# One transfer for the first layer's inputs, second biases beside the expert weights, W1's parts on ScalarE and VectorE, idle products at the start

## The chip, the cores and the metric

One core of one Trainium2 chip. A NeuronCore has TensorE (matrix products, results in PSUM), VectorE, ScalarE and GpSimd, which work on SBUF and PSUM, and queues that start DMA transfers: here SyncE's, ScalarE's and GpSimd's. Each engine runs its own list of instructions in order and waits for the others by semaphores. The metric is the device time of one execution in microseconds (us); three runs of the kernel before gave a median of 467.51 us (467.04 to 467.95).

## The reference

x is 128 graphs of 128 nodes with 128 features, adj is 128 matrices of 128x128, all float32. Two layers follow each other, each with a normalization over the features (mean 0, variance 1, eps 1e-5) and a residual:

```
z  = layernorm(x);  h = layernorm(z) * gamma + beta
x1 = x + z + relu((adj @ h) @ W_rel + b_rel + h @ W_root)          # graph layer
xf = layernorm(x1);  gates = xf @ Wg + bg;  the two largest of 8 gates choose two experts a, b
out = x1 + sum over e in (a, b) of (gelu(xf @ W1[e] + b1[e]) @ W2[e] + b2[e])
```

W1 is 8x128x256, W2 8x256x128, b1 8x256, b2 8x128. The experts' outputs are summed without a weight, so a pair of experts has one summed second bias, b2[a] + b2[b]. There are 28 pairs.

## The kernel before

**Graph stage.** 32 units of 4 graphs, software-pipelined by hand: each engine has a loop over n (line 621 on ScalarE, `slot` from line 1062 on VectorE, line 1340 on TensorE), and iteration n works on units n, n-1, n-2 and n-3. For a unit VectorE takes the statistics of x (line 714), ScalarE two square roots (536, 537), VectorE a reciprocal (721) and the coefficients bias and kappa (727, 729), and ScalarE writes the normalized gz (550). TensorE transposes adj (1211) and z (1219), ScalarE copies both out (aT 572, zT 566). TensorE makes the products with W_rel and the gates' weights (1230), which VectorE copies out (gates 706, pr 707), the product with W_root (1238) and adj's (1245); ScalarE applies relu (581), TensorE turns it back (1255), VectorE forms the row (737). Every second slot VectorE also chooses the two experts of a pair of units in 12 small steps (`top2`, from slot 5), and TensorE and VectorE count where each row goes (`mark`, `ranks_of_own`, `positions`). GpSimd then scatters the rows to DRAM, sorted by pair of experts (line 511).

**Start.** ScalarE's queue issues seven small transfers (lines 526 to 532): W_rel, W_root, gamma, beta, Wg, b_rel and bg. SyncE's issues x of unit 0, a table (`tab`: identity, triangle and constants), adj of unit 0, then the following units. `setup` and `fold_weights` on VectorE (lines 671 to 686), at the end of slot 0, derive the constants: a centering matrix, copies of the identity and of the triangle, W_rel and W_root scaled by gamma. TensorE folds Wg and beta in (lines 1334 to 1339) and VectorE takes the results out at the end of slot 1 (`fold_constants`, 688). The first square root loads ScalarE's function table. TensorE waits for all eight steps of setup and four constants before the products of unit 0 (lines 1224, 1225).

**Experts' weights.** W1, W2 and b1 of all experts lie in the tile `experts`, 514 numbers a partition for each. GpSimd splits W1 into a high part in float32r and a remainder (lines 491 to 494, tile `w1_hl`), and then builds all 28 pair sums of the second biases (lines 496 to 502, tile `b2_pair`).

**Expert stage.** 92 chunks, 64 wide ones of 256 rows and 28 narrow ones of 128; one pair of experts for each. The order is wide, wide, narrow after the first 18 and narrow alone at the end. For a chunk SyncE's queue copies the first expert's weights within SBUF (`weights`, line 430), ScalarE copies the second expert's (line 589: 596 for W1's parts, 598 for the rest), VectorE normalizes the rows (1015), TensorE transposes them (1288), ScalarE and VectorE take out a high and a low part (606, 1049; a narrow chunk one copy, 1046), TensorE multiplies with W1 (1311, narrow 1306), ScalarE applies gelu (616), TensorE multiplies with W2 (1325). `chunk_rest` (1019) builds xb, the row plus the mean kept with it plus the pair's second bias, for which VectorE loads the pair's number from a table into a register (`numbers_of`, 1035); `finish` (1052) adds xb to the product, and GpSimd scatters the result (520). Weight buffers are four deep: a buffer is free once TensorE's second product of its chunk is done (lines 432, 591).

## Time and profile before

| | |
|---|---|
| median of 3 runs | 467.51 us |
| profiled execution | 468.97 us, of which the span is 466.8 us |
| TensorE, VectorE, ScalarE, GpSimd busy | 442.4, 334.8, 358.2, 296.7 us |
| graph stage | to about 180 us |
| expert stage | from about 181 us, its last scatter at 460.06 us |

Busy time is the time in which an engine executes something; a share near 100% says that the engine has no pauses, not that it is at its peak. The timeline has the start and the length of each instruction or run of like instructions, and in brackets how long the engine had been idle before it and what ended that. Line numbers are those of the kernel before.

### The profile page before, as it was taken

To read this page: it belongs to the slowest core of one execution; us is meant where nothing else is said; L and a number is where in the kernel's file an instruction comes from. 1 tells how busy PE (TensorE), PEld (TensorE's weight loads), DVE (VectorE), ACT (ScalarE), POOL (GpSimd) and SP (SyncE) were. 2 spreads that over 40 slices of the span, in tenths; PEclk is the share of its full clock that TensorE was granted. 3 is DMA by queue.
4 is the path that set the end of the run, shared out by engine and by line. 5 is a ranking of instruction groups with operands and counts; after the bars stand their busy time and mean duration, and the time that the engine had idled before them with its cause. 6 is when DMAs were issued, how large, how long until landed. Compare 5 with 4: busy or idle time off the path is not lost.

```text
span 466.8 us, 13075 instructions
## 1 busy us (share of the span) xinstructions
PE 442.4 (95%) x3750; PEld 419.3 (90%) x3750; DVE 334.8 (72%) x1389; ACT 358.2 (77%) x977; POOL 296.7 (64%) x303
## 2 busy tenths in 40 slices
PE   3989999999999989999999999999999999999992
PEld 3778888888888878999999999999999999999992
DVE  3799999999999988879665565565565565565551
ACT  3678877787888786967768788788788788788771
POOL 0753777777777676367777777565565565665663
PEclk9999999999999999999999999999999999999998
DMA  8954666676555363366556556565556565565530
GB/s 236 297 118 136 215 190 206 215 218 190 150 172 151 95 220 108 116 196 215 184 193 214 202 186 220 192 200 189 189 198 201 184 201 196 176 197 190 176 133 2
DMA packets 89366, 84.84 MB, mean 182 GB/s; under 512 B 13176, under 2 KB 73218, under 8 KB 89296
## 3 DMA queue, kind: packets, MB, share of 16 engines
q1 hardware_dynamic: 79200, 66.80, 46.0%
q0 software_dynamic: 9088, 17.07, 10.4%
q8 instruction: 31, 0.51, 0.5%
q14 instruction: 39, 0.32, 0.2%
q10 hardware_dynamic: 1008, 0.14, 0.2%
HBM read 30.53 MB, written 22.66 MB: 114 GB/s over the span
## 4 chain that ended last, share of the span: by engine, by line
PE 67%; DVE 27%; issue 3%; ACT 1%; DMA 1%; POOL 0%; POOLq 0%; DVEq 0%; ACTq 0%
PE bank L1325 29%; PE bank L1311 19%; DVE row L737 6%; PE bank L1306 5%; PE bank L1288 4%; DVE pr L707 4%; PE bank L1230 4%; DVE st L714 3%; DVE st L745 2%; PE bank L1211 2%; DVE kappa L729 1%; PE bank L1266 1%; DVE onehot L881 1%; DVE row L752 1%; PE bank L1255 1%
## 5 line engine op out<-in xcount | busy, mean ns | idle before, releaser
L520 POOL DMA_INDIRECT out_rows<-x_adj,out_ids x156 | 155.6, 997 | 87.5 <-DVE x_adj L1058 45.4
L616 ACT ACTIVATE gT<-bank,wbuf 128x256 f32<-128x256 f32 (+1 forms) x368 | 132.3, 442 | 53.0 <-PE bank L1311 33.7
L511 POOL DMA_INDIRECT rows_by_group<-row,pos x128 | 125.7, 982 | 62.7 <-issue 39.5
L1325 PE MATMUL bank<-wbuf,gT 128*128 128x128 f32 x1248 | 154.5, 275 | 0.7 <-ACT gT L616 0.6
L1325 PEld LDWEIGHTS bank<-wbuf,gT 128*128 128x128 f32 x1248 | 146.8, 192 | 1.3 <-ACT gT L616 0.9
L1311 PE MATMUL bank<-xsT,w1buf 128*128 128x256 f32 x768 | 106.1, 287 | 0.4 <-issue 0.4
L1311 PEld LDWEIGHTS bank<-xsT,w1buf 128*128 128x128 f32 x768 | 94.6, 188 | 0.7 <-issue 0.6
L1049 DVE TENSOR_TENSOR xsT<-bank,xsT 128x256 fp32r<-128x256 f32 x64 | 27.1, 423 | 84.3 <-ACT xsT L606 84.3
L550 ACT ACTIVATE gz<-x_adj,bias,rstd 128x128 f32<-128x128 f32 x128 | 52.4, 481 | 0.0
L1015 DVE TENSOR_SCALAR xs<-rows 128x128 f32<-128x128 f32 x156 | 49.3, 359 | 0.8 <-issue 0.8
L1030 DVE SCALAR_TENSOR_TENSOR xb<-rows,b_pair 128x128 f32<-128x128 f32 x156 | 48.8, 347 | 0.0
L1255 PEld LDWEIGHTS bank<-w_back,cT 128*128 128x128 f32 x256 | 34.3, 190 | 14.3 <-issue 14.3
L598 ACT ACTIVATE wbuf<-experts 128x258 f32 (+1 forms) x92 | 45.8, 498 | 0.0
L1058 DVE TENSOR_TENSOR x_adj<-bank,xb 128x256 f32<-128x256 f32 (+1 forms) x92 | 35.3, 383 | 11.4 <-issue 5.8
L596 ACT ACTIVATE w1buf<-w_hl 128x512 fp32r x64 | 41.3, 645 | 0.0
L737 DVE SCALAR_TENSOR_TENSOR row<-gz,kappa,bank 128x136 f32<-128x136 f32 x128 | 39.2, 347 | 1.7 <-PE bank L1255 1.7
L1230 PE MATMUL bank<-w_prod,zT 128*128 128x136 f32 x256 | 36.3, 286 | 0.1
L1245 PE MATMUL bank<-aT,pr 128*128 128x128 f32 x256 | 34.0, 276 | 2.0 <-DVE pr L707 2.0
L1255 PE MATMUL bank<-w_back,cT 128*128 128x136 f32 x256 | 34.9, 280 | 0.0
L1230 PEld LDWEIGHTS bank<-w_prod,zT 128*128 128x128 f32 x256 | 32.8, 195 | 0.9 <-ACT zT L566 0.6
L1238 PE MATMUL bank<-zT,w_root 128*128 128x512 f32 x64 | 33.4, 604 | 0.0
L1245 PEld LDWEIGHTS bank<-aT,pr 128*128 128x128 f32 x256 | 31.1, 192 | 2.5 <-issue 2.5
(145 smaller groups left out, 598.2 us busy)
## 6 DMA issues: line engine op xcount, KB each, us to landing
w1buf<-w_hl SPq DMA_DIRECT2D x64, 256.0 KB
rows<-rows_by_group SPq DMA_DIRECT2D x64, 132.0 KB
wbuf<-experts SPq DMA_DIRECT2D x64, 129.0 KB
x_adj<-in_x SPq DMA_DIRECT2D x32, 256.0 KB, 3.4
x_adj<-in_adj SPq DMA_DIRECT2D x32, 256.0 KB, 3.8
wbuf<-experts SPq DMA_DIRECT2D x28, 257.0 KB
rows_by_group<-pad_rows SPq DMA_DIRECT2D x14, 264.0 KB
out_rows<-x_adj,out_ids POOLq DMA_INDIRECT x156, 2.4
```

What stands on the lines that cost most here:

```text
L511: pool.indirect_dma_start(rows_dram, bass.IndirectOffsetOnAxis(ap=pos[:, pair % 4, g:g + 1], axis=0), row[:, r, b, E:E + ROW], None).then_ ...
L520: pool.indirect_dma_start(out, bass.IndirectOffsetOnAxis(ap=out_ids[:, c % IDBUFS, j:j + 1], axis=0), ob[:, m, j], None, bounds_check=TOKE ...
L550: last = act.activation(gz[:, n % 4, b, E:GW], xin[:, n % LOADS, b], ACT.Identity, bias=bias[:, n % 4, b:b + 1], scale=rstd1[:, n % 4, 1, ...
L616: last = act.activation(gT[:, t, s, h, 0:size], ps_h[t][s][:, h, 0:size], ACT.Gelu, bias=wbuf[:, m, s, PACK - HT + h:PACK - HT + h + 1])
L737: last = dve.scalar_tensor_tensor(row[:, n % ROWS_DEEP, b, 0:GW], gz[:, n % 4, b], kappa[:, n % 4, b:b + 1], ps_x[:, b // 2, b % 2], ALU.m ...
L1015: last = dve.tensor_scalar(xs[:, t, j], rows[:, m, j, 0:P], rows[:, m, j, MEAN:MEAN + 1], rows[:, m, j, RSTD:RSTD + 1], ALU.subtract, ALU. ...
L1030: last = dve.scalar_tensor_tensor(xb[:, c % BUFS, j], rows[:, m, j, 0:P], rows[:, m, j, MID:MID + 1], b2_pair[:, bass.ds(g, 1)].rearrange( ...
L1230: last = pe.matmul(ps_p[:, b // 2, b % 2], zT[:, n % 2, b], w_prod[:, :], start=True, stop=True)
L1245: last = pe.matmul(ps_c[:, b], pr[:, n % 2, b], aT[:, n % 2, b], start=False, stop=b == UB - 1, skip_group_check=True)
L1255: last = pe.matmul(ps_x[:, b // 2, b % 2], cT[:, n % 2, b], w_back[:, :], start=True, stop=True)
L1311: last = pe.matmul(ps_h[t][s][:, h], w1buf[:, m, s, w, h * P:(h + 1) * P].bitcast(F32R), xsT[:, t, v], start=w + v == 0, stop=w == 1)
L1325: last = pe.matmul(ps_y[t][:, j], gT[:, t, s, h, j * P:(j + 1) * P], wbuf[:, m, s, HID + h * P:HID + (h + 1) * P], start=s + h == 0, stop= ...
```

## The change

- One array `first_layer` (128x403) holds the identity, Wg, bg (repeated for all partitions), gamma, beta, b_rel, W_rel and W_root. One transfer on ScalarE's queue brings it in. The table loses its identity and is loaded behind the second unit; the token numbers stand between x and adj of unit 2.
- `setup` and `fold_weights` become three functions: `fold_weights` (centering, beta, W_rel) now ahead of the reciprocal in slot 0, `fold_root` at the end of slot 0, `rank_tables` at the end of slot 1. TensorE waits for each where it is used: the products of unit 0 for three steps and one constant.
- ScalarE takes a square root of a constant first, and in the first iterations copies adj's transposes at other places. TensorE multiplies a tile of ones 16 times (512 columns, bfloat16) before anything else, and runs the products of unit 0 ahead of adj's transposes of unit 1; the product that starts the ranks moves to n = 4.
- W1's parts are made in four pieces of two experts (128x512): the high part by ScalarE, two pieces in each of its iterations 3 and 4, the remainder by VectorE, two in each of slots 4 and 5. GpSimd does neither this nor the pair sums.
- `experts` has 128 more numbers for each expert, the second bias, which thus travel with both experts' weights. `b2_of` sums them per chunk on VectorE, which loads no pair number any more. Both users of `weights` wait for that sum as well before they overwrite a buffer.

```diff
-PACK = HID + HT * P + HT
+PACK = HID + HT * P + HT + P
+B1, B2 = HID + HT * P, HID + HT * P + HT
...
+WARM = 16
...
-            load(0, lambda: sp.dma_start(tab[:, :], table).then_inc(s_tab, 16))
-            for n in range(1, LOADS):
-                load(n)
-            sp.dma_start(tok_ids[:, :], ids).then_inc(s_ids_in, 16)
+            load(0)
+            load(1)
+            sp.dma_start(tab[:, :], table).then_inc(s_tab, 16)
+            load(2, lambda: sp.dma_start(tok_ids[:, :], ids).then_inc(s_ids_in, 16))
+            load(3)
...
                 if c >= BUFS:
                     sp.wait_ge(s_y, c + 1 - BUFS)
+                    sp.wait_ge(s_b2sum, c + 1 - BUFS)
...
-            pool.wait_ge(s_w1, 16)
-            pool.tensor_copy(w1_hl[:, :, 0], experts[:, :, 0:HID]).then_inc(s_b2, 1)
-            pool.wait_ge(s_b2, 1)
-            pool.tensor_tensor(w1_hl[:, :, 1], experts[:, :, 0:HID], w1_hl[:, :, 0].bitcast(F32), ALU.subtract)\
-                .then_inc(s_b2, 1)
-            pool.wait_ge(s_b2_in, 16)
-            g = 0
-            for a in range(E - 1):
...
+            act.dma_start(first_in[:, :], first).then_inc(s_first, 16)
...
+            def w1_high(i):
+                if i == 0:
+                    act.wait_ge(s_w1, 16)
+                e = slice(PIECE * i, PIECE * (i + 1))
+                act.activation(w1_hl[:, e, 0], experts[:, e, 0:HID], ACT.Copy).then_inc(s_high, 1)
...
             act.wait_ge(s_ready, 4)
+            act.activation(sqrt_warm[:, :], eps1[:, :], ACT.Sqrt)
             for n in range(UNITS + 1):
                 if n >= 1:
                     normed(n - 1)
+                if n == 2:
+                    adj_transposed(1)
...
-                if n < UNITS:
+                if n == 1:
+                    adj_transposed(0)
+                if 2 <= n < UNITS:
                     adj_transposed(n)
+                if n in (3, 4):
+                    w1_high(2 * n - 6)
+                    w1_high(2 * n - 5)
...
+            def fold_weights():
+                dve.wait_ge(s_first, 16)
+                dve.tensor_scalar(center[:, :], ident, -1.0 / P, None, ALU.add).then_inc(s_setup, 1)
+                dve.tensor_copy(bet_mat[:, :], bet.to_broadcast([P, P])).then_inc(s_setup, 1)
+                dve.tensor_scalar(w_prod[:, E:GW], w_in[:, 0], gam, None, ALU.mult).then_inc(s_setup, 1)
...
+            def w1_low(i):
+                dve.wait_ge(s_high, i + 1)
+                e = slice(PIECE * i, PIECE * (i + 1))
+                dve.tensor_tensor(w1_hl[:, e, 1], experts[:, e, 0:HID], w1_hl[:, e, 0].bitcast(F32), ALU.subtract)\
+                    .then_inc(s_low, 1)
...
-            def numbers_of(c):
-                if c == EARLY:
-                    dve.wait_ge(s_tbm, 32)
-                numbers[c] = values(mybir.EngineType.DVE, c, slice(3, 4, 1), NG - 1)
+            def b2_of(c):
+                m = c % BUFS
+                dve.wait_ge(s_w[m], first_weights_in(c))
+                dve.wait_ge(s_w2, c + 1)
+                if c >= 2:
+                    dve.wait_ge(s_xb, c - 1)
+                dve.tensor_tensor(b2_sum[:, c % 2], wbuf[:, m, 0, B2:PACK], wbuf[:, m, 1, B2:PACK], ALU.add)\
+                    .then_inc(s_b2sum, 1)
...
-            pe.wait_ge(s_tab, 16)
+            pe.wait_ge(s_ready, 1)
+            for _ in range(WARM):
+                pe.matmul(bank7[:, 0], ones[:, :], ones[:, None, :].to_broadcast([P, UB, P]), start=True, stop=True)
+            pe.wait_ge(s_first, 16)
             adj_transposes(0)
-            pe.wait_ge(s_ready, 6)
-            pe.wait_ge(s_setup, 6)
-            pe.matmul(ps_r, ones_row[:, :], base_row[:, :, :], start=True, stop=False, skip_group_check=True)
...
+                if n == 1:
+                    products(0)
                 if n < UNITS:
                     adj_transposes(n)
-                products(n - 1)
+                if n >= 2:
+                    products(n - 1)
```

## Rows read from the trace of the kernel before

**Rows 1.** Stretches: length, each engine busy (instructions), granted clock, DMA share, GB/s.

```profile
5.00:10.00 5.00, 2.89 (x9) 2.01 (x10) 2.40 (x14) 4.19 (x10) 0.00 (x0) 1.00 0.98 277
50.00:100.00 50.00, 48.59 (x405) 43.01 (x406) 47.35 (x222) 40.44 (x117) 38.02 (x39) 1.00 0.69 212
230.00:300.00 70.00, 70.00 (x619) 70.00 (x619) 41.40 (x149) 55.65 (x149) 52.52 (x53) 1.00 0.61 202
```

**Rows 2.** Timeline of the start: start us, length us, engine, line, operation, idle before.

```profile
4.07 0.76 DVE L714 BATCH_NORM_STATS2 st<-x_adj 128x6 f32<-128x256 f32 x2 [4.07 <-DMA x_adj<-in_x]
...
4.91 1.28 ACT L536 ACT_TABLE_LOAD   x1 [4.91 <-DVE st L714]
...
6.28 1.09 PE L1211 MATMUL bank<-tab,x_adj 128*128 128x128 f32 x4 [6.28 <-DMA x_adj<-in_adj]
...
7.90 1.63 ACT L550 ACTIVATE gz<-x_adj,bias,rstd 128x128 f32<-128x128 f32 x4
...
10.51 1.09 PE L1219 MATMUL bank<-tab,gz 128*128 128x128 f32 x4
...
12.38 2.15 PE L1230 MATMUL bank<-w_prod,zT 128*128 128x136 f32 x8
...
14.57 0.19 DVE L706 COPY gz<-bank 128x32 f32<-128x32 f32 x1 [3.38 <-PE bank L1230]
...
15.86 0.60 PE L1219 MATMUL bank<-tab,gz 128*128 128x128 f32 x4
```

**Rows 3.** DMA issues: transfer, queue, count, size, us from issue to landing.

```profile
tab<-in_shape_table SPq DMA_DIRECT2D x1, 233.5 KB, 3.6
```

**Rows 4.** Timeline of slots 2 to 6: VectorE, TensorE and GpSimd.

```profile
16.87 4.18 POOL L493 TENSOR_TENSOR w_hl<-experts,w_hl 128x2048 fp32r<-128x2048 f32 x1
...
16.91 4.16 DVE L729 SCALAR_TENSOR_TENSOR kappa<-rstd,std 128x4 f32<-128x4 f32 x1
...
17.62 1.09 PE L1230 MATMUL bank<-w_prod,zT 128*128 128x136 f32 x8
...
21.00 0.18 DVE L706 COPY gz<-bank 128x32 f32<-128x32 f32 x1
21.02 8.62 POOL L499 TENSOR_TENSOR b_pair<-b2b 128x896 f32<-128x896 f32 x7
...
23.50 1.20 PE L1230 MATMUL bank<-w_prod,zT 128*128 128x136 f32 x8
...
27.53 0.18 DVE L706 COPY gz<-bank 128x32 f32<-128x32 f32 x1
...
31.42 0.19 DVE L706 COPY gz<-bank 128x32 f32<-128x32 f32 x1 [0.32 <-PE bank L1230]
...
36.26 0.18 DVE L706 COPY gz<-bank 128x32 f32<-128x32 f32 x1
```

**Rows 5.** Groups by shape (busy us, mean ns), and the xb line (shortest, median, longest ns).

```profile
L596 ACT ACTIVATE w1buf<-w_hl 128x512 fp32r x64 | 41.3, 645 | 0.0
...
L598 ACT ACTIVATE wbuf<-experts 128x258 f32 x64 | 27.6, 431 | 0.0
...
L707 DVE TENSOR_TENSOR pr<-bank,const_rel 128x512 f32<-128x512 f32 x32 | 21.8, 680 | 0.0
...
L598 ACT ACTIVATE wbuf<-experts 128x514 f32 x28 | 18.2, 649 | 0.0
...
L1030 DVE SCALAR_TENSOR_TENSOR xb<-rows,b_pair x156: 337/346/407, 192.2 to 455.8; 128x128 f32<-128x128 f32 x156
```

**Rows 6.** Timeline of ScalarE's gelus: one round of chunks, and one near the end.

```profile
299.81 1.14 ACT L616 ACTIVATE gT<-bank,wbuf 128x128 f32<-128x128 f32 x4 [0.23 <-PE bank L1306]
...
303.24 1.57 ACT L616 ACTIVATE gT<-bank,wbuf 128x256 f32<-128x256 f32 x4 [1.08 <-PE bank L1311]
...
308.54 1.14 ACT L616 ACTIVATE gT<-bank,wbuf 128x128 f32<-128x128 f32 x4 [0.23 <-PE bank L1306]
...
454.72 1.19 ACT L616 ACTIVATE gT<-bank,wbuf 128x128 f32<-128x128 f32 x4 [0.24 <-issue]
```

More of the change, by code:

```diff
@@ L80 @@
 T_COLS = T_ROW + CJ + 1
+F_IDENT = 0
+F_WG = F_IDENT + P
+F_BG = F_WG + E
+F_GAM = F_BG + E
+F_BET = F_GAM + 1
+F_BREL = F_BET + 1
+F_W = F_BREL + 1
+F_COLS = F_W + 2 * P
+WARM = 16
 NARROW_SLICES = [slice(EARLY + 2, EARLY + 2 + 3 * (LATE_WIDE // 2), 3), slice(CHUNKS - NARROW + LATE_WIDE // 2, CHUNKS)]
@@ L119, in constants, with first_layer @@
     return t, ids, pad
+def first_layer(Wg, bg, gamma, beta, b_rel, W_rel, W_root):
+    columns = [np.eye(P), Wg, np.tile(bg, (P, 1)), gamma[:, None], beta[:, None], b_rel[:, None], W_rel, W_root]
+    return np.concatenate([np.asarray(v, np.float32) for v in columns], axis=1)
 def xs_bank(c):
@@ L139, in scattered, with build @@
     return 16 * sum(tiles(i) for i in range(c % OUTBUFS, c, OUTBUFS))
-def build(nc, x, adj, W_rel, b_rel, W_root, gamma, beta, Wg, bg, W1, b1, W2, b2, table, ids, pad, out):
+def build(nc, x, adj, W1, b1, W2, b2, first, table, ids, pad, out):
     rows_dram = nc.dram_tensor("rows_by_group", [NG * REGION, ROW], F32, kind="Internal").ap()
@@ L1005, in drops @@
                 dve.wait_ge(s_rep, 5)
-            numbers = {}
             def chunk_normed(c):
@@ L1021, in chunk_rest @@
                 m, nt, i = c % ROWBUFS, tiles(c), c % IDBUFS
-                (g,) = numbers[c]
                 if c < EARLY:
@@ L1097, in slot @@
                     chunk_normed(0)
+                if n == 0:
+                    fold_weights()
                 if n < UNITS:
@@ L1111, in slot @@
                     means2(n - 3)
+                if n in (4, 5):
+                    w1_low(2 * n - 8)
+                    w1_low(2 * n - 7)
                 some(1)
@@ L1117, in slot @@
                 if n == 0:
-                    setup()
-                    fold_weights()
+                    fold_root()
                 if n == 1:
                     fold_constants()
+                    rank_tables()
             early = early_table()
@@ L1344, in _ @@
                     back(n - 3)
+                if n == 4:
+                    pe.wait_ge(s_ready, 6)
+                    pe.wait_ge(s_setup, SETUP)
+                    pe.matmul(ps_r, ones_row[:, :], base_row[:, :, :], start=True, stop=False, skip_group_check=True)
                 z_transposes(n - 1)
@@ L1397 @@
     named = [(n, _np.ascontiguousarray(inputs[n])) for n in INPUTS]
+    named.append(("first_layer", first_layer(*[_np.asarray(inputs[n]) for n in FIRST])))
     named += list(zip(["shape_table", "token_ids", "padding_rows"], constants()))
```

109 lines of the change are left out of this document (43 added, 66 removed).

## The prediction

> **What bounds the kernel now.** I read the table by stretches first, then the timeline of the start, then the groups by shape. In the graph stage (50 to 100 us) TensorE has 48.59 of 50 us and VectorE 47.35, so the two share the bound. In the expert stage (230 to 300 us) TensorE has 70.00 of 70 us, while VectorE has 41.40 and ScalarE 55.65 [rows 1]. So work that the change adds to or takes from the expert stage is free as long as TensorE stays back to back, and only three places can move the end: the start, the first graph slots, and the few chunks where ScalarE is as tight as TensorE.
>
> The start is a chain, not a busy engine. x of unit 0 lands at 4.07; ScalarE then loads its table for 1.28 us (4.91), has gz of unit 0 from 7.90 to 9.53, and TensorE only begins the products of unit 0 at 12.38 and needs 2.15 us for them; VectorE copies them at 14.57 [rows 2]. The same four transposes take 1.09 us at 6.28 and 0.60 us at 15.86 [rows 2]: TensorE ran at the lower of its two levels (1.2 GHz) to about 15 us. The granted clock column of 5 to 10 us reads 1.00 [rows 1], so here the durations tell the level and the column does not.
>
> I call slot k the stretch that begins with VectorE's copy of the gates of unit k-2. Slots 2 to 6 begin at 14.57, 21.00, 27.53, 31.42 and 36.26 [rows 2, 4]: lengths 6.43, 6.53, 3.89 and 4.84. The first two are long because of GpSimd. Its subtraction of W1's parts runs 16.87 to 21.05, and a VectorE instruction on 4 elements (kappa) that began at 16.91 ends with it, after 4.16 us; the products of unit 1 had been done at 18.71. Then GpSimd builds the 28 bias pairs for 8.62 us from 21.02, and the products of unit 2 (23.50 to 24.70) are fetched at 27.53 only [rows 4]. So 2.3 and 2.8 us, 5.1 us in all, are VectorE held beside GpSimd.
>
> **The change, part by part.** All against the profiled execution: 468.97 us, of which 466.8 are span and 2.2 lie around it; the median of the runs is 467.51.
>
> *Start, statistics.* The square-root table is loaded by a dummy before x lands: 1.28 us off the chain. ScalarE also runs the normalization of unit 0 ahead of the copy of its adjacency transposes: about 0.6 us more. From x at 4.1: statistics to 4.85, two stds to 5.4, reciprocal and bias to 5.9, gz 5.9 to 7.5 instead of 7.90 to 9.53: 2.0 us earlier. VectorE now has fold_weights between; it waits for the joined transfer. This is 206 KB, issued first on ScalarE's queue; the table of 233.5 KB took 3.6 us [rows 3], so I take 4.3 us after the start, as early as the statistics. If it took as long as the adjacency did (6.28, [rows 2]) the reciprocal would be 0.9 to 1.5 us late; that is the upper end.
>
> *Start, TensorE.* Sixteen products of 512 columns begin once GpSimd has filled their operand, its first instruction: I take 1.1 us. The 512-column product is in no row; at the low level 512 columns take 0.43 us, so all sixteen end at 8.0 if the level never rises, and at about 6.9 if it rises as far behind their start as it rose behind the z transposes of the trace, from which TensorE worked on without a pause of note (10.51 to about 15.3, before 15.86 [rows 2]). Adjacency 0 should land near 5.2 (the 233.5 KB table no longer stands ahead of it). I take: transposes of adjacency to 7.4, the three folding products to 8.0, z transposes 8.0 to 8.5, ScalarE's copy to 9.1, products of unit 0 at 9.2 and, at the high level, 1.1 us long as at 17.62 [rows 4]. Products(0) wait for one folded constant only, and stand ahead of the adjacency transposes of unit 1. VectorE copies at 10.3 instead of 14.57: 4.3 us gained. With the sixteen at the low level throughout it is 11.8 to 12.3: 2.5 gained.
>
> *GpSimd's casts and pairs gone.* Slots 2 and 3 lose the two holds. Slot 2 has no product for the way back (no unit is that far): 4.2 us, slot 3 as a plain one, 4.6, between the 3.89 and 4.84 measured for slots 4 and 5. Sum 8.8 where 12.96 stood: 4.2 us gained. What is late next there is ScalarE's own round of copies, and that is in the 4.2 and 4.6.
>
> *W1's parts on ScalarE and VectorE.* Four ScalarE copies of 128x512, at 0.645 us each [rows 5], two at the end of slots 3 and 4: 1.3 us a slot. Four VectorE subtractions of 128x512 with two inputs, 0.68 us by the pr group [rows 5], two in slots 4 and 5: 1.35 us a slot. Nothing hides them, as the next unit's normalization and copies are queued behind them on the same engine. But ScalarE's pieces and VectorE's of one slot run beside each other. Slot 4 becomes 3.9 + 1.5 = 5.4, slot 5 4.84 + 1.35 = 6.2: 11.6 where 8.73 stood, so 2.9 lost. Bounds: 0 if slack takes them all, 5.3 (four times 0.645 and four times 0.68) if none overlaps. The low parts' readers (SP's weights and ScalarE's wait ahead of experts_of(0)) come 100 us later.
>
> Slot 6 then begins at 10.3 + 4.2 + 4.6 + 5.4 + 6.2 = 30.7 instead of 36.26: 5.6 us earlier. The later graph slots are the same instructions; GpSimd's first scatters also come 5.6 us earlier and keep their distance. The transfers of the first units keep their order within SP's queue but for the table and the token numbers, which stand two loads later; both are first read after slot 1. At 277 GB/s [rows 1] the 233.5 KB are 0.8 us.
>
> *Second biases with the weights.* ScalarE's weight copies grow by 128 elements: from 0.431 (258 elements) to 0.649 (514) is 0.85 ns an element [rows 5], so 0.109 us each, 10.0 us over 92. In the pattern wide, wide, narrow (one round is 299.81 to 308.54, 8.73 us) ScalarE waits 1.08 us for TensorE's products and 0.23 us more ahead of the narrow chunk [rows 6]; three times 0.109 fits in. Only at the last narrow chunks is there but 0.24 us ahead of a gelu [rows 6], and in the change-over from stage to stage ScalarE's copies stand ahead of TensorE's next chunk. I count four copies there, 0.4 us. On VectorE 92 sums of 128x128 come in, between 0.17 and 0.35 us each (the small copies of 0.18 to 0.19 [rows 2, 4] and the xb group, 0.346 [rows 5]), I take 0.25, less the loads of a register that go; 23 us at most over a stage where it has 28.6 us free in 70 [rows 1]: nothing. The added waits for the sum (SP's and ScalarE's weights, three chunks on) look at a sum which VectorE issues before TensorE's last reader of that buffer is done; behind SP's wait are queued the row loads, eight buffers deep. The weight transfers grow by 64 KB a chunk: 6 MB in 265 us on queues that are half busy, nothing.
>
> VectorE's new sum reads two tensors of SBUF while GpSimd scatters. The xb group does so too, 156 times, and its longest took 0.407 us against a median of 0.346 [rows 5]: nothing held it. The Trainium skill ("SBUF — State Buffer", section "Who interferes with whom") says that a VectorE instruction with two inputs in SBUF contends with a GpSimd instruction that reads SBUF, through a shared port that one of them holds for a whole instruction. By the row the sums cost nothing; by the rule each could be held for a scatter.
>
> **The sum.** 4.3 + 4.2 - 2.9 = 5.6 at the start, less 0.4 behind: 5.2 us. 468.97 becomes 463.8 for a profiled execution, and 467.51 becomes 462.3 for the median.
>
> **The rivals.**
> *A. The start gives less:* TensorE is still at the low level when it is wanted, or the joined transfer is late. For: in the trace it rose only when transposes and products had run without a pause for some time. Against: the idle products leave no pause at all. Gain 2.5 instead of 4.3: 464.1. Chance 17%.
> *B. The pieces of W1 do not overlap:* 5.3 instead of 2.9 lost: 464.7. For: ScalarE and VectorE wait for each other in each unit (std, reciprocal, gz). Chance 10%.
> *C. Slower: ScalarE becomes the bound of the expert stage.* Place: the longer weight copy stands ahead of the xT copy and the gelus of the chunk. Price: up to 10.0 us. It decides once over half of it (5.6 of 10.0) is on the path; in full, 467.5 - 5.6 + 10.0 = 471.9. Against: the 1.08 us of waiting in each round [rows 6]. For: at the narrow ones there is 0.23. Chance 9%.
> *D. The pieces hide in slack:* 467.5 - 8.5 + 0.4 = 459.4. Chance 9%.
> *E. VectorE's sums are each held for one scatter.* A scatter is 52.52/53 = 0.99 us [rows 1]; that hold and 0.25 us for the sum, on 41.40/24 = 1.7 us a chunk give 2.95 where TensorE's round gives 2.91 (8.73/3): 92 times 0.04, 3.7 us: 466.0. The rule is the skill's page named above. The xb group speaks against it: 1%.
> *F. It does not do what it says:* the early gain is eaten where the graph stage hands over (rows still being scattered, the early table), and no change is left: 467.5, 4%.
>
> My forecast has the other 50%, with 460.9 to 463.6 as its own range. The range 459.4 to 466.0 takes in A, B and D. A measurement of this kernel tells 0.2% (0.9 us) from no change. Faster: 50 + 17 + 10 + 9 + 1, less 2 for A and B together with more of the price behind than I count, 85%. Same: those 2 and F, 6%. Slower: C, 9%.
>
> **What would show it.** Right: the copy of unit 0's gates near 10.3; four transposes at 0.60 us from the first; no VectorE instruction of 4 elements over 0.7 us; slots 2 and 3 under 4.7 us, slots 4 and 5 near 5.4 and 6.2; slot 6 near 30.7; the same distance from there to the first expert chunk; TensorE 70 of 70 us in the expert stage and ScalarE's waits before gelu shorter by 0.1 us a chunk. Wrong: transposes of 1.09 us after 7 us; a wait of VectorE for the joined transfer; pauses of TensorE ahead of the gelu's products after 230 us.

## The result, and the profile after

The changed kernel takes 465.05 us (median of six runs, 464.95 to 465.28), the kernel before in the same series 467.46 us (466.85 to 467.95). The ratio is 0.995, with a 95% interval of 0.9937 to 0.9963: 2.4 us faster. The forecast was 462.3 us, 5.2 us faster. The direction was right and the range held the time, but less than half of the gain came (2.4 of 5.2).

The profiled execution of after is 465.08 us long, of which 463.2 are span. First the engines on its page (busy time, share of the span, instructions):

```profile
PE 442.8 (96%) x3766; PEld 418.3 (90%) x3766; DVE 340.1 (73%) x1485; ACT 368.0 (79%) x982; POOL 279.2 (60%) x294
```

TensorE is busy for 96% of the span, so not much is left that any edit could win without taking work from it. The stretches of after, with the columns of [rows 1]:

```profile
50.00:100.00 50.00, 48.31 (x406) 42.77 (x405) 47.40 (x223) 40.26 (x117) 37.79 (x39) 1.00 0.71 211
220.00:300.00 80.00, 80.00 (x708) 80.00 (x707) 50.33 (x203) 65.40 (x169) 58.32 (x60) 1.00 0.68 221
```

Both steady stages are as they were in [rows 1]: TensorE and VectorE share the bound of the graph stage, and TensorE has 80.00 of 80 us in the expert stage, though VectorE and ScalarE do more there. So the shortfall must lie at the start, between the stages, or in what the gain was counted against. The timeline of after (start us, length us, engine, line, operation, idle before), of the start, of slots 2 to 6, of the last gates copy of the graph stage (slot 33), and of two chunks in the expert stage:

```profile
1.01 5.11 PE L1354 MATMUL bank<-ones 128*128 128x512 bf16 x16 [1.01 <-POOL ones L499]
...
4.71 0.77 DVE L725 BATCH_NORM_STATS2 st<-x_adj 128x6 f32<-128x256 f32 x2 [4.71 <-DMA x_adj<-in_x]
...
5.95 0.60 PE L1230 MATMUL bank<-first_in,x_adj 128*128 128x128 f32 x4
...
6.47 1.65 ACT L546 ACTIVATE gz<-x_adj,bias,rstd 128x128 f32<-128x128 f32 x4 [0.47 <-DVE bias L738]
...
9.61 1.17 PE L1249 MATMUL bank<-w_prod,zT 128*128 128x136 f32 x8 [0.78 <-DVE base_row L694]
...
10.81 0.19 DVE L717 COPY gz<-bank 128x32 f32<-128x32 f32 x1 [0.95 <-PE bank L1249]
...
14.80 0.19 DVE L717 COPY gz<-bank 128x32 f32<-128x32 f32 x1 [1.51 <-PE bank L1249]
...
19.40 0.19 DVE L717 COPY gz<-bank 128x32 f32<-128x32 f32 x1 [0.64 <-PE bank L1249]
...
23.52 1.29 DVE L772 TENSOR_TENSOR w_hl<-experts,w_hl 128x512 fp32r<-128x512 f32 x2
...
25.05 1.14 ACT L583 ACTIVATE w_hl<-experts 128x512 fp32r<-128x512 f32 x2
25.16 0.19 DVE L717 COPY gz<-bank 128x32 f32<-128x32 f32 x1 [0.35 <-PE bank L1249]
...
31.75 0.18 DVE L717 COPY gz<-bank 128x32 f32<-128x32 f32 x1
...
174.62 0.18 DVE L717 COPY gz<-bank 128x32 f32<-128x32 f32 x1
...
205.23 0.16 DVE L1036 COPY out_ids<-rows 128x2 uint32<-128x2 uint32 x1
205.30 0.63 DVE L1043 SCALAR_TENSOR_TENSOR xb<-rows,b_sum 128x128 f32<-128x128 f32 x2
...
230.79 0.42 DVE L1075 TENSOR_TENSOR x_adj<-bank,xb 128x256 f32<-128x256 f32 x1
```

The reader is to compare three things with the rows of before. The four adjacency transposes take 0.60 us (5.95), where they took 1.09 in [rows 2]; the products of unit 0 take 1.17 instead of 2.15 (their bracket names VectorE's base_row, but by the program they wait for zT, whose copy ended at 9.46); the gates of unit 0 are copied at 10.81 instead of 14.57. Slots 2 and 3 begin at 10.81 and 14.80 and last 3.99 and 4.60 us, where [rows 2, 4] have 6.43 and 6.53. Slots 4 and 5 last 5.76 and 6.59, where [rows 4] have 3.89 and 4.84. Slot 6 begins at 31.75; in [rows 4] it began at 36.26. That is 4.5 us earlier, yet the median fell by 2.4 only. The experiments had to find the other 2.1.

### The profile page after: what moved, and what is told of

Read it like the earlier page. It is cut to its first block, busy times and chain, and to the rows that moved or that the text cites. A ratio compares the mean times of both kernels' runs of the same rounds, so it can differ in the third digit from the quotient of the medians.

```text
span 463.2 us, 13362 instructions
## 1 busy us (share of the span) xinstructions
PE 442.8 (96%) x3766; PEld 418.3 (90%) x3766; DVE 340.1 (73%) x1485; ACT 368.0 (79%) x982; POOL 279.2 (60%) x294
## 3 DMA queue, kind: packets, MB, share of 16 engines
q0 software_dynamic: 9088, 17.07, 11.6%
## 4 chain that ended last, share of the span: by engine, by line
PE 61%; DVE 27%; issue 4%; ACT 3%; POOL 1%; DMA 1%; POOLq 0%; ACTq 0%; DVEq 0%
PE bank L1347 26%; PE bank L1333 17%; DVE row L748 5%; PE bank L1328 4%; PE bank L1310 3%; PE bank L1249 3%; DVE pr L718 3%; DVE st L725 3%; DVE st L756 2%; PE bank L1230 1%; ACT gz L546 1%; PE bank L1267 1%; POOL out_rows L522 1%; PE bank L1288 1%; DVE onehot L896 1%
## 5 line engine op out<-in xcount | busy, mean ns | idle before, releaser
L522 POOL DMA_INDIRECT out_rows<-x_adj,out_ids x156 | 153.1, 981 | 90.4 <-issue 45.7
L601 ACT ACTIVATE wbuf<-experts 128x386 f32 (+1 forms) x92 | 55.7, 605 | 0.0
L1043 DVE SCALAR_TENSOR_TENSOR xb<-rows,b_sum 128x128 f32<-128x128 f32 x156 | 48.6, 345 | 0.1
L1249 PE MATMUL bank<-w_prod,zT 128*128 128x136 f32 x256 | 35.1, 280 | 0.8 <-DVE base_row L694 0.8
L1310 PE MATMUL bank<-first_in,xs 128*128 128x128 f32 x156 | 32.2, 274 | 0.2 <-DVE xsT L1066 0.2
```

Of the source, the lines that this page charges most:

```text
L522: pool.indirect_dma_start(out, bass.IndirectOffsetOnAxis(ap=out_ids[:, c % IDBUFS, j:j + 1], axis=0), ob[:, m, j], None, bounds_check=TOKE ...
L601: act.activation(wbuf[:, m, 1, skip:PACK], experts[:, bass.ds(e, 1), skip:PACK].rearrange("p o c -> p (o c)"), ACT.Copy)\
L1043: last = dve.scalar_tensor_tensor(xb[:, c % BUFS, j], rows[:, m, j, 0:P], rows[:, m, j, MID:MID + 1], b2_sum[:, c % 2], ALU.add, ALU.add)
L1249: last = pe.matmul(ps_p[:, b // 2, b % 2], zT[:, n % 2, b], w_prod[:, :], start=True, stop=True)
```

## The experiments

All times below are medians of timed runs, with the ratio to the kernel before of the same series (median 467.3 to 467.5) and its 95% interval. "Slot k" is as in the prediction. "The distance behind the graphs" is the time from VectorE's gates copy of slot 33, the last one, to the start of the instruction with which VectorE writes the output rows of chunk 12 (174.62 and 230.79 above: 56.17); it is read from each profiled execution. A profiled execution is a single one: it can lie up to 2.4 us from the median of its kernel, and where this bears on a reading, the text says so.

### Was the profiled execution of before an ordinary one?

**The kernel before once more,** nothing edited, with a profile of its own.

> The kernel before once more, unchanged, with a profile of its own. Theory 1: the profiled execution on which the forecast rests (span 466.8, 468.97 us) was a long one; most executions are 467.5, so this profile should show a span of 465.3 to 465.9 and the difference lies in single stalls at the start or the hand-over between the stages. Rival: the span is 466.8 again, and the kernel after has something outside its span that the kernel before has not.

467.44 us, ratio 0.9999 (0.9988 to 1.0009); its profiled execution was 467.56 us, span 465.5, where the one that the prediction read was 468.97, span 466.8. Its timeline of the products of unit 0 and of slots 2 to 6:

```profile
12.39 1.69 PE L1230 MATMUL bank<-w_prod,zT 128*128 128x136 f32 x8
...
14.12 0.19 DVE L706 COPY gz<-bank 128x32 f32<-128x32 f32 x1 [2.73 <-PE bank L1230]
...
16.81 1.89 POOL L491 CAST w_hl<-experts 128x2048 fp32r<-128x2048 f32 x1 [15.46 <-DMA experts<-in_L_ffn_W]
17.87 0.19 DVE L706 COPY gz<-bank 128x32 f32<-128x32 f32 x1 [1.26 <-PE bank L1230]
18.79 4.17 POOL L493 TENSOR_TENSOR w_hl<-experts,w_hl 128x2048 fp32r<-128x2048 f32 x1
...
21.53 1.46 DVE L727 SCALAR_TENSOR_TENSOR bias<-st,rstd 128x4 f32<-128x4 f32 x1
22.98 2.05 DVE L752 COPY row<-st 128x4 f32<-128x4 f32 x1
24.94 0.18 DVE L706 COPY gz<-bank 128x32 f32<-128x32 f32 x1
29.53 0.18 DVE L706 COPY gz<-bank 128x32 f32<-128x32 f32 x1
34.55 0.19 DVE L706 COPY gz<-bank 128x32 f32<-128x32 f32 x1
```

The bracket on the cast tells that W1 landed at 16.81. In the first execution it landed 1.9 us earlier, so GpSimd's subtraction began at 16.87 [rows 4], and VectorE's kappa was caught at its very start and held for 4.16 us. Here VectorE reached its held instruction (bias, 4 elements) only at 21.53, 2.7 us into the subtraction, and it took 1.46 us; a copy of 4 elements beside the pairs took 2.05 more. Slots 2 to 5 are 3.75, 7.07, 4.59 and 5.02 us long instead of 6.43, 6.53, 3.89 and 4.84, and slot 6 begins at 34.55, 1.7 us ahead of [rows 4]. Of these 1.7, 0.45 stand ahead of slot 2: the products of unit 0 began at 12.39 in both executions, but took 1.69 us here and 2.15 there, so TensorE rose to its high level sooner. The other 1.26 us are the holds. This execution is near the median (467.56 against 467.44), and the one that the prediction read is 1.5 us above it; how often each course comes is not known, as only these two were profiled. Against this one the change has slot 6 only 2.8 us earlier.

The Trainium skill ("SBUF — State Buffer", section "Who interferes with whom") states that GpSimd shares one pair of SBUF ports with VectorE, that this pair is an exclusive lock, and that the order of issue decides who blocks. The holds agree: each ends with the subtraction (16.91 + 4.16 against 16.87 + 4.18; 21.53 + 1.46 against 18.79 + 4.17).

**W1's transfer issued later in the kernel before** (behind the loads of the fifth unit instead of ahead of them), no instruction added or removed:

```diff
-            sp.dma_start(experts[:, :, 0:HID], W1...).then_inc(s_w1, 16)
             load(LOADS)
+            sp.dma_start(experts[:, :, 0:HID], W1...).then_inc(s_w1, 16)
```

> The kernel before with W1's transfer issued behind unit 4's x and adj instead of ahead of them. Theory: GpSimd's hold moves one slot on and meets another part of VectorE's work; the total moves by up to 1.5 us either way with no instruction added (466 to 469), and the profile shows slots 2 and 3 short and 4 and 5 long. Rival: the hold costs its 5 us wherever it falls: 467.4 within 0.3.

469.15 us, ratio 1.0038 (1.0025 to 1.0051): 1.7 us slower from the order of the transfers alone. It was expected between 466 and 469, with slots 2 and 3 short. Its profiled execution is 470.67 us, 1.5 above its median, and W1 lands at 19.60 there:

```profile
21.58 4.17 POOL L493 TENSOR_TENSOR w_hl<-experts,w_hl 128x2048 fp32r<-128x2048 f32 x1
22.13 3.64 DVE L727 SCALAR_TENSOR_TENSOR bias<-st,rstd 128x4 f32<-128x4 f32 x1
```

The subtraction begins 0.55 us ahead of the bias and holds it for 3.64; slot 3 is 9.26 us long, and slot 6 begins at 37.74. So the cost of GpSimd's work on the kernel before is no fixed number: it goes with which short instruction of VectorE meets the subtraction, and when.

**GpSimd's pairs left out of the kernel before** (their buffer is zeroed; the second biases are left out of the result):

```diff
+            pool.memset(b2_pair[:, :, :], 0.0).then_inc(s_ready, 1)
-            for a in range(E - 1):
-                last = pool.tensor_tensor(b2_pair[:, g:g + n], ...)
```

> The kernel before without GpSimd's build of the 28 pairs of second biases (a tile of zeros, filled by GpSimd before x lands, stands in; the second bias is left out). Theory: the build of 8.7 us holds VectorE for 1.5 to 2.8 us in the slot that it meets: 465.0 to 466.0. Rival: the hold hides in VectorE's waits for TensorE, or only W1's subtraction holds: 467.3.

465.79 us, ratio 0.9961 (0.9948 to 0.9975): 1.65 us. The pairs were worth this, not the 2.8 us that the prediction read for them in [rows 4]. The profiled execution (467.65 us, 1.9 above its median) has W1 landing at 14.64, early as in [rows 4], and a bias held for 4.00 us; slots 2 to 5 are 6.25, 4.70, 4.72 and 4.84 us. So the pairs lengthen slot 3 by 1.83 (6.53 against 4.70), and [rows 4] gives 0.83 of that back in slot 4 (3.89 against 4.72).

### What do the idle products and the table's dummy bring?

**After without its 16 idle products** (`WARM = 16` becomes `WARM = 0`).

> The kernel after without the sixteen idle products. Theory: they pay about 2 us, since without them the transposes, the folding products and the products of unit 0 run at the lower level (the kernel before needed 2.15 us for the latter, this one 1.17) and TensorE rises only after them: gates of unit 0 copied near 12.5 instead of 10.8, 466.5 to 467. Rival: TensorE waits for ScalarE's gz (8.12) anyway, and the rest is made good in the first slots: 465.3.

468.29 us, ratio 1.0016 (1.0005 to 1.0027): 3.2 us above after, and slower than before; 466.5 to 467 was expected. The timeline:

```profile
10.15 2.15 PE L1249 MATMUL bank<-w_prod,zT 128*128 128x136 f32 x8 [0.78 <-ACT zT L562]
...
12.34 0.19 DVE L717 COPY gz<-bank 128x32 f32<-128x32 f32 x1 [2.40 <-PE bank L1249]
12.95 1.92 PE L1260 MATMUL bank<-zT,w_root 128*128 128x512 f32 x2
...
17.88 0.19 DVE L717 COPY gz<-bank 128x32 f32<-128x32 f32 x1 [3.06 <-PE bank L1249]
```

The gates come at 12.34, 1.5 us later, with products of 2.15 us as in [rows 2]. But TensorE is still at 1.2 GHz behind them (1.92 us for two products), and slot 2 takes 5.54 us instead of 3.99: another 1.6. With slot 6 at 34.85 instead of 31.75, these 3.1 us are the whole difference. I had counted the first half only (2.5 instead of 4.3 gained: 1.8).

**The idle products alone, on the kernel before:**

```diff
+            pe.wait_ge(s_ready, 1)
+            for _ in range(16):
+                pe.matmul(bank7[:, 0], ones[:, :], ones[:, None, :].to_broadcast([P, UB, P]), ...)
             pe.wait_ge(s_tab, 16)
```

> The kernel before with the sixteen idle products ahead of TensorE's first wait and nothing else. Theory: the start's chain gets 1.5 to 2 us shorter, but the first slots then meet GpSimd's hold of VectorE, which begins when W1 has landed, at the same time as before; so slot 6 begins only 0 to 1 us earlier: 466.5 to 467.4. Rival: the start's gain is carried through whole: 465.5.

466.68 us, ratio 0.9987 (0.9976 to 0.9998): 0.8 us only. Timeline, then one stretch with the columns of [rows 1]:

```profile
1.00 6.54 PE L1332 MATMUL bank<-ones 128*128 128x512 bf16 x16 [1.00 <-POOL ones L483]
7.38 0.60 PE L1211 MATMUL bank<-tab,x_adj 128*128 128x128 f32 x4
...
10.20 1.01 PE L1219 MATMUL bank<-tab,gz 128*128 128x128 f32 x4 [0.51 <-ACT gz L550]
11.99 2.03 PE L1230 MATMUL bank<-w_prod,zT 128*128 128x136 f32 x8
```

```profile
10.00:15.00 5.00, 4.80 (x21) 3.98 (x22) 1.79 (x10) 3.25 (x9) 0.00 (x0) 0.66 0.95 291
```

The transposes at 7.38 run at the high level (0.60 us, as at 15.86 in [rows 2]). Then TensorE has to wait for gz, and at 10.20 the same shape takes 1.01 us again, the products 2.03; the granted clock of 10 to 15 us is 0.66. The level was gained early and given back before the products of unit 0. In after the earlier table load and normalization bring z sooner, and the products are at the high level. So 3.2 us within the change and 0.8 alone: the idle products paid in full only with the earlier normalization. Their 0.8 us are not seen in this profile: it is a long execution (467.61, 0.9 above its median), its copy at 14.06 and slot 6 at 34.78 are those of the second profile of before (14.12 and 34.55). Nor does it show the rival that was expected, a gain at the start that GpSimd's hold takes back, for against that second profile there is no gain at the start; whether other executions have one stays open.

**After without the dummy that loads the square-root table** (`act.activation(sqrt_warm...)` removed).

> The kernel after without ScalarE's first dummy square root, so that the table is loaded when the first statistics are there. Theory: the load of 1.28 us is on the chain in full, gz of unit 0 from 7.75 instead of 6.47, and is kept to the end: 466.2 to 466.4. Rival: TensorE's or the transfers' pace is the bound of the start: 465.1.

468.09 us, ratio 1.0006 (0.9994 to 1.0017): 3.0 us above after, where 1.2 to 1.3 were expected. Timeline:

```profile
5.86 1.28 ACT L532 ACT_TABLE_LOAD   x1 [5.86 <-DVE st L724]
7.15 0.30 ACT L532 ACTIVATE std<-st,eps 128x4 f32<-128x4 f32 x1
...
8.11 1.65 ACT L546 ACTIVATE gz<-x_adj,bias,rstd 128x128 f32<-128x128 f32 x4 [0.47 <-DVE bias L737]
```

gz begins 1.64 us later (8.11 against 6.47), of which 0.3 is x itself landing later in this execution (5.01 against 4.71). The gates are copied at 12.45. By its profile (467.34) the last output row is 2.3 us later, of which 0.5 arise between chunks 40 and 45, which I cannot explain. The runs lie between 466.58 and 469.01, and the rest of the 3.0 us of the median is open. The Trainium skill ("ScalarE: Activation LUTs", section "What ACT_TABLE_LOAD costs") gives 1283 ns for the load and some 1380 ns more for a drain at each switch of tables. The load agrees. But it begins 0.09 us after the end of VectorE's statistics (5.77), for which the square root waits, and the square root starts 0.01 us after its end (5.86 + 1.28), so no drain is seen here on either side, and the measurement decides.

### Who should compute W1's parts, and when?

**W1's parts on GpSimd again,** all else as in after:

```diff
+            pool.wait_ge(s_w1, 16)
+            pool.tensor_copy(w1_hl[:, :, 0], experts[:, :, 0:HID]).then_inc(s_high, 1)
+            pool.wait_ge(s_high, 1)
+            pool.tensor_tensor(w1_hl[:, :, 1], ..., ALU.subtract).then_inc(s_low, PIECES)
-                    w1_high(2 * n - 6)
-                    w1_high(2 * n - 5)
-                    w1_low(2 * n - 8)
-                    w1_low(2 * n - 7)
```

> The kernel after, with W1's parts made by GpSimd again as before (one copy, one subtraction). Theory 1: the pieces cost 3.6 us in slots 4 and 5 (12.35 us where the kernel before had 8.73), and GpSimd's two instructions hold VectorE for about 2.5 us in slot 3: 463.7 to 464.5, a little faster than the 465.05 of the kernel after. Rival: holds of 4 us as the subtraction lasts, and the slots 4 and 5 do not get shorter by more than 2: 466.5 to 467.

464.41 us, ratio 0.9932 (0.9919 to 0.9946): 0.6 us faster than after, as expected. Timeline:

```profile
16.85 4.18 POOL L509 TENSOR_TENSOR w_hl<-experts,w_hl 128x2048 fp32r<-128x2048 f32 x1 [0.16 <-POOL w_hl L507]
...
18.60 2.45 DVE L741 SCALAR_TENSOR_TENSOR bias<-st,rstd 128x4 f32<-128x4 f32 x1
...
21.11 0.18 DVE L720 COPY gz<-bank 128x32 f32<-128x32 f32 x1
...
25.73 0.19 DVE L720 COPY gz<-bank 128x32 f32<-128x32 f32 x1 [1.04 <-PE bank L1249]
...
30.58 0.18 DVE L720 COPY gz<-bank 128x32 f32<-128x32 f32 x1
```

The hold is still there, 2.45 us at 18.60, and slot 3 is 6.17 us where after has 4.60: it costs 1.6. But slots 4 and 5 are plain ones here: 4.62 and 4.85, together 9.47. In after they are 12.35, so the pieces cost 2.9 us. At slot 6 this part of the change loses 1.2 us (30.58 against 31.75) in these two executions. The last graph slots and the first chunks take 0.5 of that back: the last output row is 0.63 us earlier than in after, which is what the medians say.

**The same with the joined transfer on SP's queue behind x** (this edit is shown below, where it stands alone).

> The kernel after with W1's parts on GpSimd and the joined transfer behind x of unit 0. Theory: 464.4 less 0.4, 464.0. Rival: the hold moves against the slots as the start moves, as in the kernel before, and gives another value, 463.5 to 465.5.

466.60 us, ratio 0.9973 (0.996 to 0.9987), with single runs from 464.6 to 469.0, wider than any other kernel here; 464.0 was expected, or 463.5 to 465.5. The profiled execution, the longest of the runs, shows the bad case:

```profile
18.40 4.17 POOL L509 TENSOR_TENSOR w_hl<-experts,w_hl 128x2048 fp32r<-128x2048 f32 x1 [0.16 <-POOL w_hl L507]
18.48 4.11 DVE L739 SCALAR_TENSOR_TENSOR bias<-st,rstd 128x4 f32<-128x4 f32 x1
22.63 1.65 ACT L550 ACTIVATE gz<-x_adj,bias,rstd 128x128 f32<-128x128 f32 x4 [3.02 <-DVE bias L739]
...
27.79 2.02 PE L1247 MATMUL bank<-w_prod,zT 128*128 128x136 f32 x8
29.85 0.19 DVE L718 COPY gz<-bank 128x32 f32<-128x32 f32 x1 [3.62 <-PE bank L1247]
```

The subtraction started 0.08 us ahead of the bias and held it in full (4.11 us). ScalarE waited 3.02 us, TensorE ran dry, and its products fell back to 2.02 us. Slots 3 and 4 are 7.84 and 7.19 us, 15.03 together, where after's slot 3 and the plain slot 4 above make 9.22: a hold of 4.11 us cost 5.8. So GpSimd's version has the lower median in one placing and a bad one in the next; the pieces are the steadier choice.

**One piece a slot** instead of two: ScalarE's in slots 3 to 6, VectorE's in 4 to 7.

```diff
-                if n in (3, 4):
-                    w1_high(2 * n - 6)
-                    w1_high(2 * n - 5)
+                if n in (3, 4, 5, 6):
+                    w1_high((3, 4, 5, 6).index(n))
```

> The kernel after with W1's pieces one a slot: ScalarE's copies in iterations 3, 4, 5, 6 and VectorE's subtractions in slots 4, 5, 6, 7 instead of two each in 3, 4 and in 4, 5. Theory 1: the price of the pieces (2.9 us over the same two slots without them) is the part that no wait hides; with one a slot ScalarE's 0.58 us falls in its wait for the statistics and VectorE's first one in its wait for TensorE, three of VectorE's stay: 1.9 us, so 1.0 faster than the kernel after, 464.1. Rival: from slot 5 VectorE and TensorE are both full, each piece costs its 0.65 us wherever it stands: 465.0.

464.19 us, ratio 0.9932 (0.9917 to 0.9948): 0.9 us better than after, as expected (464.1). Slots 2 to 7 begin at 11.06, 15.05, 19.65, 24.90, 30.38 and 35.91, where after has 10.81, 14.80, 19.40, 25.16, 31.75 and 37.23: from slot 3 to slot 7 it is 1.6 us shorter. One piece still stands in slot 7, so the fair count ends at slot 8 (41.36 against 42.17): 1.06 us shorter. A single piece lies better beside the other work of a slot than a pair does.

**One piece a slot, a slot earlier** (ScalarE 2 to 5, VectorE 3 to 6).

> The same, one slot earlier: ScalarE's copies in iterations 2 to 5, VectorE's subtractions in slots 3 to 6. Theory 1: two of VectorE's pieces fall in slots 3 and 4, where it waited 0.64 and 0.35 us for TensorE's products, so 1.3 us of price is left: 463.5. Rival: W1 has not landed when ScalarE reaches its first copy (near 14.9; it landed at 14.9 and 16.8 in the two profiles of the kernel before), ScalarE waits, and the gain goes: 465 or over.

464.17 us, ratio 0.9931 (0.9914 to 0.9948). The same, where 463.5 was expected, so the slack of slot 3 is no greater: it became 5.12 us long, and TensorE waited for gz there (`16.92 0.66 PE L1236 MATMUL` stood behind 0.42 us of idle time ended by ScalarE's gz). That ScalarE's own round is the bound of the first slots is my reading of that wait.

### Does the joined transfer delay x?

**The joined transfer on SP's queue behind unit 0's x** instead of first on ScalarE's:

```diff
-            load(0)
+            load(0, lambda: sp.dma_start(first_in[:, :], first).then_inc(s_first, 16))
-            act.dma_start(first_in[:, :], first).then_inc(s_first, 16)
```

> The kernel after with the joined transfer issued on SyncE's queue between x and adj of unit 0 instead of on ScalarE's queue ahead of all. Theory: x of unit 0 landed at 4.71 where the kernel before had 4.07 because the 206 KB went out beside it; behind x it lands at 4.1 again, and the chain is 0.5 us shorter unless VectorE then waits for the joined transfer: 464.5. Rival: x's landing varies by itself or the joined transfer becomes the late one: 465.0 to 465.6.

464.68 us, ratio 0.9937 (0.9922 to 0.9951), 0.4 us better than after, inside the intervals. Timeline:

```profile
3.64 0.76 DVE L723 BATCH_NORM_STATS2 st<-x_adj 128x6 f32<-128x256 f32 x2 [3.64 <-DMA x_adj<-in_x]
...
6.35 1.65 ACT L544 ACTIVATE gz<-x_adj,bias,rstd 128x128 f32<-128x128 f32 x4 [1.43 <-DVE bias L736]
```

x lands at 3.64 instead of 4.71: the joined transfer beside it had cost 1.07 us. This is no chance of one execution: x landed at 3.62 to 3.71 in the four profiles with the joined transfer behind it, and at 4.61 to 5.01 in all nine with it beside x. But gz begins only 0.12 earlier, since VectorE's reciprocal stands behind the folding, and that behind the joined transfer, which lands at 5.45. One wait took the other's place. In this pair of profiles the last output row comes 0.12 us earlier too, so no more than the 0.4 us of the medians is shown for it, if that.

### What do the second biases cost in the expert stage?

**After without the sums** (`b2_of` and the waits on it removed, the sum's buffer zeroed once; the second biases are left out of the result, their transfer and their copy stay).

> The kernel after without the 92 sums of the second biases on VectorE (a tile of zeros stands in, so the second bias is left out); the weights still carry 128 numbers more. Theory 1: the sums are what costs 1.0 us between the first expert chunk and the twelfth, where VectorE also builds the late table: 464.1, and the distance of the first to the twelfth chunk as in the kernel before (37.5 us). Rival: ScalarE's longer copies are the cost: 465.0.

464.69 us, ratio 0.9936 (0.9922 to 0.9949): 0.4 us, between the two that were expected (464.1 and 465.0).

**The same, and the second biases not moved at all** (a chunk's pack is 514 numbers again).

> The kernel after with neither the sums nor the 128 further numbers (second bias left out). Theory 1: the copies add next to nothing, so this equals the kernel without sums, 464.0. Rival: if the copies were the cost it is 464.0 here while the kernel without sums stays at 465.0. A third way, TensorE's pace in the steady expert stage hangs on neither: then nothing moves after the twelfth chunk in either.

464.24 us, ratio 0.9932 (0.9918 to 0.9945): 0.8 us in all. The distance behind the graphs tells where: 54.98 in the first execution of before and 55.29 in the second, 56.17 in after, 55.14 without sums, 54.80 without the second biases at all. So before chunk 12 is out the sums cost 1.0 us and the second biases' transfer and ScalarE's longer copies 0.34 us. From there to the last row it is 224.76 and 224.74 us in the two of before, 224.54 in after, but 224.84 in both runs without sums. So after takes 0.3 of the 1.0 us back in the expert stage (its last row comes 0.70 us later than without sums, 455.33 against 454.63), and the time outside the span is 0.3 us shorter in after (1.9 against 2.2): that leaves the 0.4 us of the medians. The output rows of chunk 12 in the run without sums, and then the line of the sum (line, operation, count; shortest, median, longest ns) in after:

```profile
229.79 0.41 DVE L1075 TENSOR_TENSOR x_adj<-bank,xb 128x256 f32<-128x256 f32 x1
```

```profile
L1054 DVE TENSOR_TENSOR b_sum<-wbuf x92: 270/281/331, 186.0 to 451.3; 128x128 f32<-128x128 f32 x92
```

At least 54 of the 92 ran while a scatter was on. With a longest of 331 ns none was held by one.

**The sum later,** directly ahead of the work that reads it, to take it out of the way of the finish of an earlier chunk:

```diff
-                if c - 2 < CHUNKS:
-                    b2_of(c - 2)
                 finish(c - 4)
...
                 if c - 2 < CHUNKS:
+                    b2_of(c - 2)
                     chunk_rest(c - 2)
```

> The kernel after with VectorE's sum of a chunk directly ahead of its use (chunk_rest), behind finish and the steps of the late table, instead of ahead of finish. Theory 1: the 0.8 us that the sums cost are VectorE's load over the chunks 0 to 12, where it also builds the late table; TensorE waits there for VectorE's low part, so the place of the sum within the step does not matter: 465.0. Rival: the sum delays finish, which TensorE's next product waits for, and its place is the cost: 464.3.

465.98 us, ratio 0.9970 (0.9961 to 0.9979): 0.9 us slower than after. Neither expectation had that. Its timeline:

```profile
205.42 0.28 DVE L1054 TENSOR_TENSOR b_sum<-wbuf 128x128 f32<-128x128 f32 x1
205.62 0.16 DVE L1036 COPY out_ids<-rows 128x2 uint32<-128x2 uint32 x1
205.81 0.62 DVE L1043 SCALAR_TENSOR_TENSOR xb<-rows,b_sum 128x128 f32<-128x128 f32 x2
```

xb starts 0.19 us after the start of the copy ahead of it; in after it is 0.07 (205.23 and 205.30). The sum begins at 205.42 and lasts 0.28, and xb, which reads it, starts 0.11 us after its end. So the likely cause is that the sum's result is now too fresh: xb waits for it, 0.12 us a chunk, in each of the nine chunks that I read. The distance behind the graphs grew by 0.62 to 56.79, and from there to the last row it is 224.82, 0.28 more than in after: together the 0.9 us of the medians. No run separates the freshness from the sum's other effects at its new place.

### Put together

**One piece a slot early, the joined transfer behind x, and the sum late:**

> Three moves at once on the kernel after: pieces one a slot from iteration 2, the joined transfer behind x of unit 0, the sum behind finish. Theory 1: the first gives 1.6, the second 0.3, the third 0: 463.2. Rival, if W1 is late for the first piece: 464.7.

465.15 us, ratio 0.9957 (0.9942 to 0.9973), where 463.2 was expected: the sum's place eats what the other two bring.

**One piece a slot (3 to 6, 4 to 7) and the joined transfer behind x, the sum left where it is:**

> The kernel after with W1's pieces one a slot (from iteration 3) and the joined transfer behind x of unit 0. Theory: the two gains (0.9 and 0.4 us) are in different places of one chain and add up: 463.8. Rival: they do not: 464.2.

463.78 us, ratio 0.9922 (0.9907 to 0.9936). As expected (463.8), it has the lowest median of all, 3.7 us below before and 1.3 below after; its interval against before does not overlap that of after (0.9937 to 0.9963), but it does overlap that of one piece a slot alone. Slot 6 begins at 30.27.

## Why the prediction was only half right

*What bounds the kernel:* held. TensorE is at 80.00 of 80 us in the expert stage, and from chunk 12 to the last row after is 0.2 us shorter than before: nothing is lost there. The start, the first slots and the change-over made up the gain and the loss.

*The gain was counted against an execution that was longer than usual.* This is the largest failed step. The sum was made against the profiled 468.97 us and then taken whole from the median, 467.51. But 1.5 us of the time against which it was counted stood in that execution only, and the holds are 1.26 of them. The prediction read "2.3 and 2.8 us, 5.1 us in all" for them in [rows 4]; the second profile of before has slot 6 at 34.55 instead of 36.26, and the pairs left out brought 1.65 us. The mechanism was right, its size is not constant: in the two profiles the holds differ by 1.26 us with W1 landing at 14.90 and 16.81, the time of the rise to TensorE's high level makes another 0.45, and issuing W1's transfer later cost 1.7 us in the median. That the range held the time is in part luck, as its two ends (D and E) stood for other mechanisms than those that were off.

*Start:* expected copy of unit 0's gates 10.3, measured 10.81. The high level came in time, as forecast (transposes 0.60, products 1.17); the idle products ended at 6.12, where 6.9 was given, and at 7.54 in the run on the kernel before, so their end varies. The term that was off is x: I left it at 4.1, and it landed at 4.71, because the joined transfer travelled beside it. I had asked of the joined transfer whether it comes late itself, and not what it does to x. In first_behind_x, x is back at 3.64 and the joined transfer is what is waited for, so moving it brought 0.4 us at most.

*The idle products:* direction right, price too low: rival A had 1.8 us for their absence (2.5 instead of 4.3), the runs 3.2. Slot 2 at the low level was not in my sum. The gates copy without them, 12.34, lies at the end of the 11.8 to 12.3 that was given for it.

*Slots 2 and 3:* 8.8 expected, 8.59 measured. No VectorE instruction of 4 elements is held there any more.

*Slots 4 and 5:* 11.6 expected, 12.35 measured. The price of the pieces, 2.9 us, is what the runs show (12.35 less 9.47), and 2.9 is what was forecast, so rival B (5.3) and rival D (0) fell. Mis-sized was the base: I took 3.89 and 4.84 from [rows 4] as plain slots, but plain ones are 4.62 and 4.85 (4.72 and 4.84 without the pairs). The 3.89 stood behind a slot in which kappa was held. The normalized z does not need kappa, so TensorE had the next unit's z transposes done (26.62 + 0.66 = 27.28) before VectorE fetched the gates at 27.53, and slot 4 caught up. With W1's parts on GpSimd again the held instruction was the bias, for which z does wait: its transposes began at 22.78, behind the fetch at 21.11, and slot 4 was 4.62. So a slot behind a stall can be shorter than a plain one, and it depends on what the stall held.

*Slot 6* so began at 31.75, not 30.7: 1.05 us, 0.5 of it from the start, 0.75 from slots 4 and 5, less 0.2 from slots 2 and 3.

*Behind the graphs:* 0.4 expected, 0.9 to 1.2 measured (56.17 against 55.29 and 54.98). The prediction counted ScalarE's copies there (0.4; 0.34 measured) and gave the sums nothing, by an average over the steady stage. They cost 1.0 us by the profiles in the change-over, of which 0.4 is left in the medians. VectorE is still at the last graphs there, and each sum stands ahead of work that others wait for; that this is why they cost something is argued, and not shown by a run. The cost of a sum (0.25) was near the measured 0.281, and the spread of 270 to 331 ns shows that rival E did not happen. Rival C (ScalarE the bound of the expert stage) fell too.

The sum of the misses: 1.46 (468.97 less 467.51) + 1.05 (slot 6) + 0.57 behind the graphs (1.19, that is 56.17 less 54.98, without the forecast 0.4 and the 0.22 by which after is shorter behind chunk 12) is 3.08. Less 0.29 us around the span (1.88 in after, 2.17 before) this is 2.79, near the 2.75 from 462.3 to 465.05. This is an account by single profiled executions. That the order of the transfers moves the time of before is shown by a run; how often each case comes is not, beyond what the medians say.

*Open:* why the table's dummy brings 3.0 us when 1.64 are seen at the start, how the idle products alone bring 0.8 us, and why the sums cost what they do in the change-over.

## What to carry to other kernels

Before taking a gain from a stall in one profiled execution, ask what sets its length, and whether the stretch behind it catches up; where it depends on when a transfer lands beside a GpSimd instruction, compare the execution with the median and take a second one if there is any. Count an added transfer against the ones that fly beside it, and an added instruction where the stages change over, not by the slack of the steady stage. Keeping TensorE busy early pays in full only if its real work then follows without a pause, and here an operation that feeds another on the same engine was better issued some instructions earlier than needed.

## What the runs showed of the hardware

- GpSimd's 4.2 us subtraction held VectorE instructions on 4 elements for 1.46, 2.45, 3.64, 4.00, 4.11 and 4.16 us, by the moment at which they met it; a hold of 4.11 us was followed by TensorE's products at 2.02 us instead of about 1.1.
- Of 92 VectorE sums with both inputs in SBUF at least 54 ran while a GpSimd scatter was on, and none took over 331 ns.
- A transfer of 201.5 KB on ScalarE's queue beside unit 0's x let x land at 4.61 to 5.01 us; behind x on SyncE's queue, x landed at 3.62 to 3.71.
- TensorE at the high level at 7.38 us (0.60) was back at the low one at 10.20 (1.01 us for the same shape) after a wait for ScalarE, with a granted clock of 0.66 for 10 to 15 us.
- A VectorE instruction that reads the result of the one but one ahead of it started 0.12 us later behind that one (0.19 against 0.07) than one whose input had long been ready; the run in which this stood in the chunks was 0.9 us slower.
